# Routed feed-forward with expert and share read two tiles ahead, four row and weight buffers, and routing steps of a batch in later slots

### What does this kernel compute?

```python
def _L0_ffn_ref(x, ...):                      # TOP_K = 2 of 8 experts, one shared expert
    hs = jnp.einsum('bsd,ndf->nbsf', x, sw1) + sb1[:, None, None, :]
    shared_out = jnp.einsum('nbsf,nfd->bsd', _swiglu(hs), sw2) + sb2.sum(0)
    probs = jax.nn.softmax(x @ gate_w + gate_b, axis=-1)
    topk_probs, topk_idx = jax.lax.top_k(probs, TOP_K)
    cw = jnp.sum(jax.nn.one_hot(topk_idx, N_EXPERTS) * topk_probs[..., None], axis=2)
    hr = jnp.einsum('bsd,edf->ebsf', x, rw1) + rb1[:, None, None, :]
    out_e = jnp.einsum('ebsf,efd->ebsd', _swiglu(hr), rw2) + rb2[:, None, None, :]
    return shared_out + jnp.einsum('ebsd,bse->bsd', out_e, cw)

x = x + _L0_attn_a_ref(_layernorm(x), ...)
x = x + _L0_ffn_ref(_layernorm(x), ...)
x = x + _L0_attn_b_ref(_layernorm(x), ...)
x = x + _L0_ffn_ref(_layernorm(x), ...)
```

### What was edited?

In the experts, `ids` and `shr` get six buffers in place of three, and the row and weight buffers are four in place of three, with their waits moved by one tile. VectorE does `e_where` of tile n + 2 ahead of the gate of tile n + 1, in place of `e_where` of tile n behind it. In the attention and the sequence, the steps of a batch's routing are spread over two later batches: parts of the logits, the exponentials and the ranks, and the whole chain on VectorE, move to the batch after the next. So do some scatters of the sequence; what is left of the last batches runs behind the last slot. `combined` is split into its two additions in the slots t = 2 and t = 7. The core of the diff (left out: the renamed semaphores, the index changes from 3 to 4 and 6 on TensorE and ScalarE, and the lines that set `p`, the batch two before):

```diff
         ycb = sb("ycb", [P, 2, T, 2, D])
-        ids = sb("ids", [P, 3, G4], mybir.dt.int32)
-        shr = sb("shr", [P, 3, G4])
+        ids = sb("ids", [P, 6, G4], mybir.dt.int32)
+        shr = sb("shr", [P, 6, G4])
         idf = sb("idf", [P, 2, G4])
         at[:] = [0, 0]
-        xbuf = part(0, [3, G4 * XW])
-        wbuf = part(0, [3, WW])
+        xbuf = part(0, [4, G4 * XW])
+        wbuf = part(0, [4, WW])
         xTs = part(0, [2, GT])
...
                     sp_.wait_ge(s["r_ss%d" % (c % 2)], 16 * (c // 2 + 1))
-                reached(sp_, s["r_dt"], q - 2)
-                reached(sp_, s["r_dn"], 5 * routed_until(k, n - 2))
+                reached(sp_, s["r_dt"], q - 3)
+                reached(sp_, s["r_dn"], 5 * routed_until(k, n - 3))
                 if what == "s":
...
                     rows = xs_dram[bass.ds(first, GT)]
-                sp_.dma_start(xbuf[:, q % 3], rows.rearrange("(p j) c -> p (j c)", j=G4)).then_inc(s["r_dx%d" % (q % 3)], 16)
+                sp_.dma_start(xbuf[:, q % 4], rows.rearrange("(p j) c -> p (j c)", j=G4)).then_inc(s["r_dx%d" % (q % 4)], 16)
                 if what == "r":
...
                     done = [m for m in range(n) if stream()[m][0] == "r"]
-                    if len(done) >= 3:
-                        sp_.wait_ge(s["r_db"], k * NQ + done[-3] + 1)
+                    if len(done) >= 4:
+                        sp_.wait_ge(s["r_db"], k * NQ + done[-4] + 1)
                     elif k > 0:
                         sp_.wait_ge(s["r_db"], k * NQ)
-                    sp_.dma_start(wbuf[:, i % 3], wp[bass.ds(e, 1)].rearrange("o p w -> p (o w)")).then_inc(s["r_dw%d" % (i % 3)], 16)
+                    sp_.dma_start(wbuf[:, i % 4], wp[bass.ds(e, 1)].rearrange("o p w -> p (o w)")).then_inc(s["r_dw%d" % (i % 4)], 16)
 
...
             def attend(b, last):
-                if b >= 2:
-                    r_scatter(routed(0, b - 2), 0, 3)
                 if b >= 1:
...
                 if b >= 2:
+                    r_scatter(routed(0, b - 2), 0, 3)
+                norm_power(b, 0)
+                if b >= 2:
                     r_scatter(routed(0, b - 2), 3, T)
-                norm_power(b, 0)
                 norm_power(b, 1)
...
                     n = b * T + t
-                    if b >= 2 and t >= 1:
-                        r_scatter(routed(1, b - 2), t - 1, t if t < T - 1 else T)
+                    if b >= 3 and t < 4:
+                        r_scatter(routed(1, b - 3), 4 + t, 5 + t)
                     if 0 < t < T - 1:
...
                         scaled_rows(*follow(b, t, par))
-                    if t == 1 and b >= 1:
+                    if t == 2 and b >= 1:
                         r_power(routed(1, b - 1))
+                    if t >= 6 and b >= 2:
+                        r_scatter(routed(1, b - 2), 2 * (t - 6), 2 * (t - 5))
                     if t in (5, 6) and not (isinstance(b, int) and b >= B - 2):
...
             r_power(routed(1, B - 1))
+            r_scatter(routed(1, B - 3), 4, T)
             r_scatter(routed(1, B - 2), 0, T)
...
             def attend(b, last):
-                r = routed(0, b - 1)
+                r, p = routed(0, b - 1), routed(0, b - 2)
                 for t in range(T):
...
                         exps(b, t + 1)
+                    if p and t == 0:
+                        r_turned(p, 2, 7)
+                    if p and t == 2:
+                        r_exp(p)
+                    if r and t in (6, 7):
+                        r_turned(r, t - 6, 7)
                     act.wait_ge(s["a_pt"], b * T + t + 1)
...
                         rows_full(b + 1, "a")
-                    if r and t in (2, 3):
-                        r_norm(r, 4 * (t - 2), 4 * (t - 1))
-                    if r and t in (4, 5, 6):
-                        r_turned(r, t - 4, 7)
-                    if r and t == T - 1:
-                        r_exp(r)
+                    if r and t in (3, 4):
+                        r_norm(r, 4 * (t - 3), 4 * (t - 2))
                 if not last:
...
                 r = routed(k, B - 1)
+                r_turned(routed(k, B - 2), 2, bank)
+                r_exp(routed(k, B - 2))
                 r_norm(r, 0, T)
...
                         rows_norm(b + 2, t - T + 2)
-                    if r and t in (2, 3):
-                        r_norm(r, 4 * (t - 2), 4 * (t - 1))
-                    if r and t in (4, 5, 6):
-                        r_turned(r, t - 4, 3)
-                    if r and t == T - 1:
-                        r_exp(r)
+                    if r and t in (3, 4):
+                        r_norm(r, 4 * (t - 3), 4 * (t - 2))
                 if last:
...
                 r = routed(k, B - 1)
+                r_logits(routed(k, B - 2), 2, bank)
+                r_ranks(routed(k, B - 2), bank)
                 for h in range(3):
...
                         rows_t(b + 1)
+                    if p and t == 0:
+                        r_logits(p, 2, 7)
+                    if p and t == 2:
+                        r_ranks(p, 7)
+                    if r and t in (6, 7):
+                        r_logits(r, t - 6, 7)
                     if r and t in (5, 6, 7):
-                        r_logits(r, t - 5, 7)
-                    if r and t in (4, 5, 6):
-                        r_turn(r, t - 4, 7)
+                        r_turn(r, t - 5, 7)
                     if t >= 1:
...
                         front(*follow(b, t, par)[:2])
+                    if p and t == 0:
+                        r_logits(p, 2, 3)
+                    if p and t == 2:
+                        r_ranks(p, 3)
+                    if r and t in (6, 7):
+                        r_logits(r, t - 6, 3)
                     if r and t in (5, 6, 7):
-                        r_logits(r, t - 5, 3)
-                    if r and t in (4, 5, 6):
-                        r_turn(r, t - 4, 3)
-                    if r and t == T - 1:
-                        r_ranks(r, 3)
+                        r_turn(r, t - 5, 3)
                 if last:
...
                 dve.wait_ge(s["r_ch"], (k + 1) * B * RN)
-                reached(dve, s["r_dw0"], 16 * ((k * NR_T + 2) // 3))
+                reached(dve, s["r_dn"], 5 * k * NR_T)
                 then(dve.tensor_tensor(counts, run[:], run0, ALU.subtract))
...
                 r = routed(k, B - 1)
-                r_chain(routed(k, B - 2), 19, RN + 1, bank)
+                r_chain(routed(k, B - 2), 0, RN + 1, bank)
                 r_stats(r)
...
                     return
-                x = xbuf[:, q % 3].rearrange("p (j c) -> p j c", j=G4)
+                x = xbuf[:, q % 4].rearrange("p (j c) -> p j c", j=G4)
                 eq, far = idf[:, 0, :], idf[:, 1, :]
...
                 dve.wait_ge(s["r_mp"], k + 1)
-                reached(dve, s["r_ys%d" % (i % 3)], 16 * G4 * (i // 3))
+                reached(dve, s["r_ys%d" % (i % 3)], 16 * G4 * (i // 3 - 1))
                 reached(dve, s["r_dn"], 5 * i)
...
                 dve.wait_ge(s["r_dn"], 5 * i + 2)
-                dve.tensor_tensor(shr[:, i % 3, :], x[:, :, D + 3], eq, ALU.mult).then_inc(s["r_dn"], 1)
-                dve.tensor_tensor(ids[:, i % 3, :], far, eq, ALU.subtract).then_inc(s["r_dn"], 1)
+                dve.tensor_tensor(shr[:, i % 6, :], x[:, :, D + 3], eq, ALU.mult).then_inc(s["r_dn"], 1)
+                dve.tensor_tensor(ids[:, i % 6, :], far, eq, ALU.subtract).then_inc(s["r_dn"], 1)
                 dve.wait_ge(s["r_dn"], 5 * i + 4)
-                dve.tensor_tensor(shr[:, i % 3, :], shr[:, i % 3, :], x[:, :, D + 2], ALU.add).then_inc(s["r_dn"], 1)
+                dve.tensor_tensor(shr[:, i % 6, :], shr[:, i % 6, :], x[:, :, D + 2], ALU.add).then_inc(s["r_dn"], 1)
 
...
                 q, what, i, own = tile(k, n)
-                w = wbuf[:, i % 3] if what == "r" else wsh[:]
+                w = wbuf[:, i % 4] if what == "r" else wsh[:]
                 dve.wait_ge(s["r_dy"], q + 1)
...
             def experts(k):
+                e_where(k, 0)
+                e_where(k, 1)
                 e_gate(k, 0)
                 for n in range(NQ):
+                    if n + 2 < NQ:
+                        e_where(k, n + 2)
                     if n + 1 < NQ:
                         e_gate(k, n + 1)
-                    e_where(k, n)
                     e_bias(k, n)
 
-            def combined(k, b):
+            def combined(k, b, parts=(0, 1)):
                 c = k * B + b
                 x = X[:, b * T:(b + 1) * T, :]
-                dve.wait_ge(s["r_yl%d" % (b % 2)], 16 * (c // 2 + 1))
-                dve.wait_ge(s["r_sx"], (k + 1) * NG)
-                dve.tensor_tensor(x, x, ycb[:, b % 2, :, 0, :], ALU.add).then_inc(s["r_yx"], 1)
-                dve.wait_ge(s["r_yx"], c + 1)
-                dve.tensor_tensor(x, x, ycb[:, b % 2, :, 1, :], ALU.add).then_inc(s["r_ya"], 1)
+                if 0 in parts:
+                    dve.wait_ge(s["r_yl%d" % (b % 2)], 16 * (c // 2 + 1))
```

(65 more changed lines are left out.)

### Where does the old version spend its time?

How to read it: one execution, slowest core, us unless ns; L and a number is a source line. 1 busy time by engine, 2 the same in 40 slices (tenths; PEclk the granted TensorE clock), 3 DMA queues, 4 the chain that set the end, 5 groups by cost and what they waited for, 6 DMA issues and landing times. The chain is left out here.

```text
span 2040.3 us, 24188 instructions
## 1 busy us (share of the span) xinstructions
PE 1363.3 (67%) x6780; PEld 1062.2 (52%) x6780; DVE 969.0 (47%) x3134; ACT 727.0 (36%) x1631; POOL 858.8 (42%) x1000
## 2 busy tenths in 40 slices
PE   4988888844666665527988778777764566665640
PEld 4877777733344333316776566666663344343330
DVE  4766766652232222135777577665654222322223
ACT  3555555521222222224554454444322122222220
POOL 0134443442333334432446566475566133334450
PEclk9999999967777777758998788888886777777775
DMA  6000110122322332321111121110102323223227
GB/s 146 6 27 33 34 36 31 35 83 93 90 78 84 84 91 77 87 83 42 63 63 71 41 79 40 48 61 22 66 22 97 107 73 92 82 79 87 81 69 247
DMA packets 79896, 144.47 MB, mean 71 GB/s; under 512 B 16882, under 2 KB 37929, under 8 KB 76692
## 3 DMA queue, kind: packets, MB, share of 16 engines
q1 hardware_dynamic: 56236, 105.61, 16.6%
q0 software_dynamic: 18176, 34.14, 5.0%
q10 hardware_dynamic: 5352, 3.17, 0.8%
HBM read 91.45 MB, written 57.42 MB: 73 GB/s over the span
## 5 line engine op out<-in xcount | busy, mean ns | idle before, releaser
L462 POOL DMA_INDIRECT expert_rows<-AF,ids x312 | 309.1, 991 | 526.2 <-ACT AF L633 451.1
L933 PE MATMUL PS<-mk,AF 128*128 128x128 f32 x440 | 100.5, 372 | 343.8 <-DMA AF<-sorted_rows 335.9
L450 POOL DMA_INDIRECT sorted_rows<-xrow,pos x256 | 259.7, 1014 | 159.2 <-DVE pos L1370 82.9
L614 ACT ACTIVATE AF<-PS 128x512 f32<-128x512 f32 x110 | 65.7, 597 | 545.1 <-PE PS L933 545.1
L933 PEld LDWEIGHTS PS<-mk,AF 128*128 128x128 f32 x440 | 68.5, 189 | 360.4 <-DMA AF<-sorted_rows 342.5
L1433 DVE SCALAR_TENSOR_TENSOR AF<-PS,AF 128x512 f32<-128x512 f32 x78 | 58.5, 751 | 391.5 <-PE PS L946 391.5
L946 PE MATMUL PS<-AF 128*128 128x512 f32 x312 | 221.6, 851 | 0.0
L956 PEld LDWEIGHTS PS<-AF 128*128 128x128 f32 x624 | 107.2, 242 | 60.1 <-issue 59.7
L1146 PE MATMUL PS<-wt,AF 128*128 128x256 f32 x512 | 134.4, 410 | 0.0
L1047 PE MATMUL PS<-AF 128*128 128x128 f32 x1024 | 127.1, 278 | 2.7 <-DVE AF L1604 2.7
L1047 PEld LDWEIGHTS PS<-AF 128*128 128x128 f32 x1024 | 123.0, 194 | 7.8 <-issue 5.6
(11 more groups left out here) (282 smaller groups left out, 3090.3 us busy)
## 6 DMA issues: line engine op xcount, KB each, us to landing
AF<-sorted_rows SPq DMA_DIRECT2D x110, 264.0 KB, 2.8
AF<-expert_weights SPq DMA_DIRECT2D x78, 257.0 KB, 3.2
ycb<-expert_rows SPq DMA_DIRECT2D x16, 1024.0 KB, 6.7
AF<-decay_rows SPq DMA_DIRECT2D x8, 2048.0 KB, 7.2
sorted_rows<-xrow SPq DMA_DIRECT2D x16, 528.0 KB, 2.8
expert_rows<-AF,ids POOLq DMA_INDIRECT x312, 2.3
sorted_rows<-zeros SPq DMA_DIRECT2D x16, 264.0 KB, 2.2
X<-in_L_attn_a_Q_dram SPq DMA_DIRECT2D x8, 512.0 KB, 4.3
```

The costliest lines, as they stand in the source:

```text
L450: pool.indirect_dma_start(xs_dram, bass.IndirectOffsetOnAxis(ap=pos[:, par, t, n:n + 1], axis=0), xrow[:, par, t, :], None).then_inc(s["r_ ...
L462: pool.indirect_dma_start(y_dram, bass.IndirectOffsetOnAxis(ap=ids[:, i % 3, j:j + 1], axis=0), ybuf[:, i % 3, j * P:(j + 1) * P], None, b ...
L933: m = pe.transpose(PS[:, q % 2, j * P:(j + 1) * P], x[:, j, 0:D], ident)
```

### What were the times without the change?

| | before |
|---|---|
| time of the profiled execution | 2042.11 us |
| its span | 2040.3 us |
| TensorE busy | 1363.3 us (67%) |
| VectorE busy | 969.0 us (47%) |
| ScalarE busy | 727.0 us (36%) |
| GpSimd busy | 858.8 us (42%) |
| mean granted TensorE clock | 0.805 of full speed |
| idle time of TensorE ahead of the transposes of L933, most of it ended by the row loads | 343.8 us |
| DMA | 144.47 MB, mean 71 GB/s |

### What happened to the run time?

Change in run time: -17.3%.

| | before | after |
|---|---|---|
| median time | 2044.07 us | 1690.9 us (1690.89 to 1690.91) |
| ratio to before | | 0.8272, 95% interval 0.8237 to 0.8308 |
| span of the profiled execution | 2040.3 us | 1689.0 us |
| TensorE busy | 1363.3 us | 1214.8 us |
| GpSimd busy | 858.8 us | 870.6 us |

The account below looks back on a forecast made before the run. Waits for row loads bounded routed tiles in the expert stages; GpSimd's scatters would bound them next. 2044 - 348 (stages) + 18 (hand-over) - 10 (slots) = 1704 us, with jitter 1715 us, range 1665 to 1820.

Parts of the forecast that it names:

- The loop: Expert stages: reading ids and shares earlier, with four buffers, removes the DMA wait (3.75 us in the timeline) from nearly all routed tiles.
- The new bound: Expert stages: GpSimd's four scatters, 0.98 us each with 0.30 us between, take 5.1 us a routed tile; TensorE about 3.5 us.
- The size of a stage: Each expert stage: 103 + 120 = 223 us in place of some 397 us, saving some 174 us, 348 us in both.
- the 12 us of a group: Expert stages: each of ten groups of two routed and one shared tile takes about 12 us, 120 us a stage.
- The clock: Expert stages: granted TensorE clock some 0.85 to 0.9, against 0.95 in the attention where TensorE is busy 86%.
- Routing steps in later slots: Routing batches: VectorE no longer waits inside a batch, giving back 5 to 15 us; the sum uses 10 us.
- the later hand-over: Hand-over to experts: chain behind the last slot, eight more scatters in the second stage; about 18 us later in both together.
- the 11 us added for jitter: Total time: some jitter between GpSimd and TensorE raises the summed 1704 us to 1715 us.

### Why was the prediction right, and where a term was off?

The change makes the kernel 17% faster (2044.07 to 1690.9 us). The main cause: in both expert stages each routed tile had waited for its own row load, and now the tiles follow the pace of GpSimd's scatters. A stage from its first to its last scatter took 379.6 us and takes 201.1 us, and the two stages together lost 357 us, where the span lost 351.

**The loop.** The prediction said that a tile's load was issued only behind VectorE's read of ids and shares, which stood behind the gate of the next tile, and that both the early read and the fourth buffer take this off the path. That was right. The timeline of the kernel before has the start of the loop here:

```profile
1906.12 3.14 PE L946 MATMUL PS<-AF 128*128 128x512 f32 x4
...
1909.36 0.75 DVE L1433 SCALAR_TENSOR_TENSOR AF<-PS,AF 128x512 f32<-128x512 f32 x1 [6.77 <-PE PS L946]
```

The hidden product ended at 1909.26 us, the gate at 1910.11, the read at 1910.81; the load went out at 1911.61, the transposes of the next tile but one began at 1914.32, and the next hidden product ended at 1918.85. That is a loop of 9.6 us around one tile, of which TensorE's part is 4.5 us at the low clock and would be 2.3 us at full clock (7.4 us in all, an estimate with the 1.88 us of a hidden product at full clock). With one buffer more the same way spans two tiles, by that estimate some 3.7 us each, below the 5.1 us of GpSimd, and with the early read the gate and the read are not in it. What the prediction did not see is that one of the two is enough: with the old place of the read and four buffers the first stage took 203.0 us, with the early read and three buffers 200.9 us, and with neither 378.4 us.

**The new bound.** The prediction named GpSimd: four scatters of 0.98 us with 0.30 us between, 5.1 us a routed tile. That was right. The 39 routed tiles of a stage took 201.1 us, 5.2 us each, and in neither stage did two scatters start more than 1.73 us apart. The waits of the second stage have GpSimd's own (us in total, times, longest):

```profile
POOL expert_rows L462 <- ACT AF L636: 41.1, 36, 30.4
POOL expert_rows L462 <- issue: 34.5, 113, 0.3
```

Less the 30.4 us ahead of the first scatter, 45.2 us are left in 148 pauses, 0.31 us each: once it had begun, GpSimd paused no longer than the 0.3 us that lie between any two scatters. With one of the four scatters left out a stage took 163.5 us. With a fourth buffer for the results, which took away most of ScalarE's wait for landings (69.9 to 9.9 us), it stayed at 201.0 us. The Trainium skill, Perfetto Trace Analysis, in "What 'DMA-bound' means", names this case: a DMA sequencer whose track is solid slices, where the window is the making of descriptors and not the movement of data. The trace agrees: 147 scatters of 0.99 us in 200 us with 0.30 us between them, while the DMA engines were busy for 0.54 of the time.

**The size of a stage.** The prediction took 397 us for a stage, from the transposes of the first routed tile on, and set 223 us against it: ten groups of two routed and one shared tile at 12 us, then 19 routed tiles at 5.4 us. From those transposes to the last scatter a stage took 401 us before and takes 216 us, so 185 us were saved and not 174. The term that was too large is the 12 us of a group. At 1.29 us a scatter GpSimd needs 10.3 us for the eight of a group, and TensorE was faster than that: in the changed kernel the hidden products of the shared tiles came 9.14 us apart in the first six groups, and 9.2 to 11.2 us apart once TensorE had run ahead. Two of the lines:

```profile
530.38 1.88 PE L957 MATMUL PS<-AF,wsh 128*128 128x512 f32 x4
...
539.52 1.88 PE L957 MATMUL PS<-AF,wsh 128*128 128x512 f32 x4
```

**The clock.** The prediction expected a granted clock of 0.85 to 0.9 in the experts, from 0.95 in the attention where TensorE is busy 86%; it was 0.93 in the first stage and 0.97 in 155 us of the second. The Trainium skill, Perfetto Trace Analysis, "Matmul Optimizations", says that TensorE's power follows its use, so that matmuls should run back to back. By that rule the busy time of a matmul falls too once the waits go, and it did: in the same 200 us of the first stage 434 matmuls took 127.2 us before (293 ns each), 795 took 163.2 us after (205 ns each).

**The hand-over and the slots.** Here a step failed, in size and sign: "Routing steps in later slots no longer make VectorE wait inside a batch; I give that 5 to 15 us back." Nothing came back. Both terms together, 18 us for the later hand-over and 10 us back, were put at +8 us. Outside the two stretches that begin with the transposes of the first routed tile, the span grew by 18.5 us: 12.7 us ahead of the first, 4.0 us between them and 1.8 us at the end. So the later hand-over alone was about the right size, with more of it in the first half than forecast. The later slots without the change of the expert loop cost 21 us of span (ratio of the times 1.0104, 1.0069 to 1.0138), and the expert loop without the later slots has a span 16.6 us shorter than both together.

That the total came out only 24 us too high (1690.9 against 1715 us) is in part luck. The two stages saved 370 us by the prediction's own marks and not 348, and the 11 us added for jitter were not needed; against that stand the 18.5 us outside in place of 8. These errors leave 22 of the 24 us.

The first hand-over shows where the slots cost. VectorE's map of tiles is the last step of a stage's routing, and the expert tiles need it; its first operation is L1384 in the kernel before and L1399 in the changed one. These are the timelines of GpSimd, and then of VectorE, at the end of the attention in the changed kernel:

```profile
412.36 1.03 POOL L450 DMA_INDIRECT sorted_rows<-xrow,pos  x1 [0.20 <-issue]
...
423.80 0.95 POOL L450 DMA_INDIRECT sorted_rows<-xrow,pos  x1 [0.31 <-issue]
424.78 1.04 POOL L489 TENSOR_TENSOR nrm<-nrm,half 128x4 f32<-128x4 f32 x1
437.13 1.64 POOL L440 TENSOR_TENSOR frs<-fve,half 128x8 f32<-128x8 f32 x1 [11.31 <-DVE fve L1299]
```

```profile
419.37 0.29 DVE L1624 COPY AF<-PS 128x128 f32<-128x128 f32 x1 [1.87 <-PE PS L1058]
...
425.85 0.16 DVE L1646 TENSOR_TENSOR nrm<-nrm 128x4 f32<-128x4 f32 x1 [5.17 <-POOL nrm L489]
...
427.11 0.22 DVE L1323 TENSOR_TENSOR lgr<-PS,bc 128x64 f32<-128x64 f32 x1
...
434.44 0.17 DVE L1385 CAST pos<-posf 128x16 int32<-128x16 f32 x1
...
456.83 0.16 DVE L1399 TENSOR_TENSOR nev<-run,consts 128x8 f32<-128x8 f32 x1
```

And of VectorE in the kernel before:

```profile
416.13 0.28 DVE L1604 COPY AF<-PS 128x128 f32<-128x128 f32 x1
...
419.80 0.22 DVE L1353 COPY cum<-PS 128x64 f32<-128x64 f32 x1
...
422.42 0.17 DVE L1370 CAST pos<-posf 128x16 int32<-128x16 f32 x1
...
444.82 0.16 DVE L1384 TENSOR_TENSOR nev<-run,consts 128x8 f32<-128x8 f32 x1
```

The tile map starts 12.0 us later, in three pieces. The last copy of the attention comes 3.2 us later (419.37 against 416.13), so the slots gave nothing back inside the batches; how much they cost there is less sure, as in the kernel with the expert loop alone, whose attention is that of the kernel before, this copy came at 417.98. Then the root of the last norm now stands behind ten scatters on GpSimd, and VectorE waits 5.17 us for it: from the start of that copy to the start of the remaining chain it is 7.7 us in place of 3.7. Last, VectorE's chain of the last batch but one runs there in full, 7.5 us in place of 2.8. 3.2 + 4.1 + 4.7 us make the 12.0 us. No run took the three pieces apart.

The second half is less sure. From the last scatter of the first stage to the second tile map it took 663.1 us before and 661.6 us with the expert loop alone, and 667.8 us in the changed kernel. The five variants of the changed kernel that keep the later slots took 671.6 to 676.3 us. So the later slots cost something there too, between 5 and 13 us.

Part of this cost does not show in the five parts of the execution, since the new expert loop also shortened the way from the tile map to the first scatter: 63.7 and 63.2 us before, 57.2 and 58.7 us with the expert loop alone, 58.1 and 56.2 us in the changed kernel. With the later slots alone it was 63.6 and 61.2 us.

### What carries over to other kernels?

A load that is issued behind a read of its own buffer makes a loop. Write down the loop with its durations and count how many tiles it spans. Here one buffer more made it span two tiles in place of one, and taking the read out of it opened it as well; once the next engine bounds, doing both buys nothing. Price the next bound before the change (here 4 x 1.28 us of GpSimd issue), and take no wait for that engine's results as a bound of its own until another buffer has been tried. A change with two halves wants each timed alone: here one half gave all of 18% and the other took 1% back.

### What did the runs show of the hardware?

Scatters on GpSimd came at 1.26 to 1.29 us for long stretches, with one gap near each start of the experts: 4.04 us idle at 448.2 us and 4.06 us at 1554.6 us in the kernel before, 4.34 us at 460.2 us and 3.78 us at 1385.8 us in the changed one, where nothing that the profile shows was waited for. Each time VectorE was in its tile map, with 128x312 operations that follow each other without pauses, from 1385.1 to 1388.8 us in the last case. The Trainium skill, SBUF — State Buffer, "Who interferes with whom", says that a VectorE instruction with two SBUF inputs contends with a GpSimd instruction that reads SBUF, for a shared pair of ports; the same section also reports a probe in which such an operation did not stall a DMA issued from GpSimd. The traces agree in time only. The gap stood in every kernel between the first and the second scatter of the last batch's sixteen, and SyncE issued its first five row loads in the same time (from 1384.43 us in the last case). No run took these apart, so the cause stays open.

A chain of waits can name the wrong engine. In the changed kernel it put 54% of the stretch from 1500 to 1560 us on the landing of scatters, and the engine that set the pace, GpSimd, had 2.7% in it. The chain follows the last releaser, and that was a landing; with a fourth result buffer ScalarE's wait for landings fell from 69.9 to 9.9 us and the stage stayed at 201 us, so it held nothing up.
